# Linear attention's per-batch side work spread over its tiles, and the softmax maxima as further rows of the second scores' operands

**Profiler page.** How to read it: one execution, slowest core, us unless ns; L and a number is a source line. 1 busy time by engine, 2 the same in 40 slices (tenths; PEclk the granted TensorE clock), 3 DMA queues, 4 the chain that set the end, 5 groups by cost and what they waited for, 6 DMA issues and landing times.

```text
span 253.5 us, 7312 instructions
## 1 busy us (share of the span) xinstructions
PE 211.7 (84%) x2828; PEld 137.2 (54%) x2836; DVE 173.6 (69%) x417; ACT 154.2 (61%) x277; POOL 145.0 (57%) x199
## 2 busy tenths in 40 slices
PE   8977889878788795896988898979799899889992
PEld 3644546355555454564666666754466466455661
DVE  4135656876484836749796687947977974999686
ACT  2478765567855574494555555568666578566670
POOL 6830000134565863377258887647789884876771
PEclk9999999999999999897699999999999999999997
DMA  2566200000000000000000000000000010000010
GB/s 44 122 153 172 71 3 3 3 0 3 4 3 0 3 3 0 3 5 0 3 0 3 0 3 0 4 3 1 3 3 1 0 23 4 0 20 3 3 23 21
DMA packets 8396, 4.51 MB, mean 18 GB/s; under 512 B 7556, under 2 KB 7852, under 8 KB 8364
## 3 DMA queue, kind: packets, MB, share of 16 engines
q1 hardware_dynamic: 8364, 4.06, 6.7%
HBM read 3.53 MB, written 0.52 MB: 16 GB/s over the span
## 4 chain that ended last, share of the span: by engine, by line
PE 35%; DVE 27%; issue 12%; ACT 10%; POOL 8%; SPq 6%; DMA 1%; DVEq 0%; POOLq 0%; ACTq 0%
PE bank L1367 33%; DVE shared L1328 2%; POOL stat L349 2%; DVE nmx L1118 2%; POOL oTx L486 1%; DMA w1s<-in_w1r_dram 1%; DVE L L1295 1%; POOL shared L419 1%; ACT early L665 1%; DVE oT L1148 1%; ACT qT L801 1%; ACT oT L650 1%; DVE nmr L1127 1%; DVE shared L958 1%; SPq L238 1%
## 5 line engine op out<-in xcount | busy, mean ns | idle before, releaser
L1367 PE MATMUL bank<-early 64*64 64x256 f32 (+5 forms) x556 | 58.2, 355 | 12.0 <-DVE early L848 3.0
L419 POOL TENSOR_TENSOR shared<-shared 128x512 f16<-128x512 f32 x44 | 51.3, 1165 | 17.2 <-ACT shared L786 14.5
L1367 PEld LDWEIGHTS bank<-early 64*64 64x64 f32 (+3 forms) x556 | 31.1, 127 | 30.4 <-ACT early L552 5.5
L1328 DVE SCALAR_TENSOR_TENSOR shared<-bank,qT 128x512 f32<-128x512 f32 x44 | 29.7, 688 | 12.4 <-ACT qT L801 11.8
L349 POOL TENSOR_TENSOR stat<-stat,neghalf 128x4 f32<-128x4 f32 x14 | 14.2, 1014 | 38.2 <-DVE stat L933 36.4
L786 ACT CAST shared<-shared 128x512 f16<-128x512 f32 x44 | 27.0, 614 | 12.1 <-DVE shared L1328 12.1
L801 ACT ACTIVATE qT<-bank 128x512 f32<-128x512 f32 x44 | 26.3, 597 | 10.5 <-PE bank L1367 10.3
L486 POOL TENSOR_TENSOR oTx<-oT,oTx 128x512 f16<-128x512 f32 x16 | 18.7, 1169 | 21.6 <-ACT oTx L656 21.5
L1367 PE MATMUL bank<-onehot,w3h 128*128 128x512 f16 x88 | 26.3, 380 | 3.6 <-DVE shared L1328 3.5
L1367 PE MATMUL bank<-qT,shared 64*64 64x128 f32 (+1 forms) x320 | 20.7, 337 | 9.1 <-DVE shared L958 5.7
L1367 PE MATMUL bank<-onehot,w1h 128*128 128x512 f16 x88 | 26.2, 380 | 0.3 <-ACT qT L801 0.3
(11 more groups left out here) (235 smaller groups left out, 452.4 us busy)
## 6 DMA issues: line engine op xcount, KB each, us to landing
early<-in_tcn_w_dram SPq DMA_DIRECT2D x2, 320.0 KB, 4.2
w1s<-in_w1m_dram SPq DMA_DIRECT2D x2, 256.0 KB, 3.6
qT<-in_w3m_dram SPq DMA_DIRECT2D x2, 256.0 KB, 3.5
out_dram<-L SPq DMA_DIRECT2D x8, 64.0 KB, 1.7
qw<-in_attn_q_dram SPq DMA_DIRECT2D x4, 64.0 KB, 2.5
hTs<-in_w2m_dram SPq DMA_DIRECT2D x1, 256.0 KB
cos<-in_cos_t_dram SPq DMA_DIRECT2D x2, 96.0 KB, 2.6
sin<-in_sin_t_dram SPq DMA_DIRECT2D x2, 96.0 KB, 2.1
```

Of the source, the lines that this page charges most:

```text
L419: nc.gpsimd.tensor_tensor(hhx[:, i, 1, :], hh[:, u % RING, :], hhx[:, i, 0, :], ALU.subtract).then_inc(S["lo_ready"], 1)
L1328: V_.scalar_tensor_tensor(hh[:, u % RING, :], bank[B_BANK[u % 2]][:, :], HH_SCALE / FFN_SCALE, sil[:, u % 2, :], ALU.mult, ALU.mult).then_ ...
L1367: return nc.tensor.matmul(out_, l_, r_, start=a, stop=z, skip_group_check=skip)
```

**Starting point.**

| | us |
|---|---|
| median of 3 runs | 254.31 (253.91 to 254.62) |
| the profiled execution | 255.38 |
| span in its profile | 253.5 |
| PE busy | 211.7 (84%) |
| DVE busy | 173.6 (69%) |
| ACT busy | 154.2 (61%) |
| POOL busy | 145.0 (57%) |

**Computes.**

```python
h = tok(x)                                   # dilated convolutions, log_softmax
h = h + linear_attention(layernorm(h))
h = h + ffn(layernorm(h))

def linear_attention(s):                     # 8 heads, no softmax
    qs = einsum('bti,hij->bhtj', s, Q)
    Omega = einsum('bhtj,buj->bhtu', qs, s) * tril
    return einsum('bhtu,bhui->bti', Omega, einsum('hij,buj->bhui', E, s))

def ffn(x):                                  # 4 query heads, 2 key heads, 16 channels each
    h = rmsnorm(x, ln1_w)
    q, k, v = rope(h @ wq.T), rope(h @ wk.T), h @ wv.T
    scores = where(causal, q @ k.T / 4, -1e30)
    x = x + (softmax(scores) @ v) @ wo.T
    flat = rmsnorm(x, ln2_w)
    return x + top2_of_8_experts(flat)
```

**Modification.** Three things are changed. In the linear attention the side work of a pair is placed at other tiles, spread over four, with `s` and the outer sums held for each pair instead of in two turns (`sd`, `sTd` and `Ms` with four places). The two inverse roots of the second layer norm, one after the other for pairs 0 to 2, become one call on two columns, as it was already for pair 3. In the softmax attention the transposed maxima are written by ACT into rows 96 to 107 of the query operands, scaled by a selector that leaves each head its three rows, and the key operands have ones in the rows that belong to them; those come from eight copies of POOL. So the second scores contract over 108 rows and the matmuls through `selh` are gone, as is DVE's copy to `nmT`. The last sequence's copy stands ahead of the third exponential of the sequence before it. The last tile's projection and the second pair's transposes for the experts move up by one place in PE's list.

```diff
@@ -20,6 +20,8 @@
 FREED = (1, 0, 0, 1, 2, 1, 2, 2, 3, 3, 3)
 FILLED = (3, 6, 8, 11)
 NEG = -1e30
+ROW_M = 6 * HD
+K_ROWS = ROW_M + 3 * NH
 
 
 ATT_SCALE, FFN_SCALE, HH_SCALE = 64.0, 16.0, 4.0
...
-        selh = sb("selh", [P, NH, P], bf16)
+        headsel = sb("headsel", [P, 4])
         neghalf = sb("neghalf", [P, 4])
...
         shared = sb("shared", [P, 12288])
-        sTd = shared[:, 0:1024].rearrange("p (x t) -> p x t", x=2)
-        Ms = shared[:, 1024:1792].rearrange("p (x b k u) -> p x b k u", x=2, k=3, u=C)
+        sTd = shared[:, 0:2048].rearrange("p (x t) -> p x t", x=PAIRS)
+        Ms = shared[:, 2048:3584].rearrange("p (x b k u) -> p x b k u", x=PAIRS, k=3, u=C)
+        sd = shared[:, 3584:5632].rearrange("p (x a d v) -> p x a d v", x=PAIRS, a=4, d=2)
         om = shared[:, 11264:12288].rearrange("p (a c) -> p a c", a=2)
         rq = shared[:, 8704:9216].rearrange("p (a c) -> p a c", c=P)
 
...
                                               pattern=[[0, NH], [sgn, P]], channel_multiplier=-sgn))
-            link(nc.gpsimd.memset(selh[:, :, :], 1.0))
-            link(nc.gpsimd.affine_select(out=selh[:, :, :], in_=selh[:, :, :], compare_op=ALU.is_ge, fill=0.0, base=0,
-                                         pattern=[[-3, NH], [0, P]], channel_multiplier=1))
-            const(nc.gpsimd.affine_select(out=selh[:, :, :], in_=selh[:, :, :], compare_op=ALU.is_ge, fill=0.0, base=2,
-                                    pattern=[[3, NH], [0, P]], channel_multiplier=-1))
+            def row_select(col, first, fill):
+
+                c_ = headsel[:, col:col + 1]
+                link(nc.gpsimd.affine_select(out=c_, in_=c_, compare_op=ALU.is_ge, fill=fill, base=-first,
+                                             pattern=[[0, 1]], channel_multiplier=1))
+
+            link(nc.gpsimd.memset(headsel[:, 0:3], 0.0))
+            link(nc.gpsimd.memset(headsel[:, 1:2], 1.0))
+            row_select(0, ROW_M + 6, 1.0)
+            row_select(1, ROW_M + 6, 0.0)
+            row_select(2, ROW_M + 9, 1.0)
+            row_select(2, ROW_M + 6, 0.0)
+            row_select(2, ROW_M + 3, 1.0)
+            const(nc.gpsimd.tensor_scalar(headsel[:, 3:4], headsel[:, 2:3], -1.0, 1.0, ALU.mult, ALU.add))
...
 
+            def key_ones(i):
+
+                g4 = slice(4 * i, 4 * i + 4)
+                if i == 0:
+                    pool.wait_ge(S["rstd_ready"], 2)
+                    pool.wait_ge(S["q_ps"], 1)
+                for kv in range(NKV):
+                    nc.gpsimd.tensor_copy(qkT[ROW_M:K_ROWS, g4, NH + kv, :], headsel[ROW_M:K_ROWS, kv:kv + 1].unsqueeze(2)
+                                          .to_broadcast([K_ROWS - ROW_M, 4, P])).then_inc(S["ones_ready"], 1)
+                    pool.wait_ge(S["ones_ready"], 2 * i + kv + 1)
...
                                         .to_broadcast([P, 4, V]), ALU.subtract).then_inc(S["h_ready"], 1)
 
-            def variance2_root(p):
-                inverse_root(12, 11, p, "var2_ready", "rstd2_ready")
-
-            def last_roots():
-
-                g4 = slice(TILES - 4, TILES)
-                pool.wait_ge(S["var2_ready"], PAIRS)
+            def second_roots(p):
+
+                g4 = slice(4 * p, 4 * p + 4)
+                pool.wait_ge(S["var2_ready"], p + 1)
                 nc.gpsimd.tensor_tensor(stat[:, 13:15, g4], stat[:, 11:13, g4],
                                         neghalf[:, 0:4].unsqueeze(1).to_broadcast([P, 2, 4]), ALU.pow) \
                     .then_inc(S["rstd2_ready"], 1)
 
-            def square2_root(p):
-                inverse_root(6, 5, p, "q1_ready", "rinv_ready")
...
                     low_rows(g - 1)
-                if s == 0 and p + 1 < PAIRS:
-                    first_split(p + 1)
-                if s == 0 and p >= 2:
-                    second_split(p - 2)
+                if g == 0:
+                    first_split(1)
+                if g in (1, 2):
+                    key_ones(g + 1)
+                if g == 2:
+                    variance_root(2)
+                if g == 3:
+                    first_split(2)
                 if g == 4:
                     first_h(0)
-                if s == 1 and p:
-                    first_h(p)
-                if s == 2 and p:
-                    variance2_root(p - 1)
-                if s == 3:
-                    if p:
-                        square2_root(p - 1)
-                    if p + 2 < PAIRS:
-                        variance_root(p + 2)
+                    variance_root(3)
+                if g == 5:
+                    first_h(1)
+                if g == 6:
+                    first_split(3)
+                if g == 7:
+                    second_roots(0)
+                if g == 8:
+                    second_split(0)
+                if g == 9:
+                    first_h(2)
+                if g == 11:
+                    second_roots(1)
+                    first_h(3)
+                if g == 12:
+                    second_split(1)
+                if g == 14:
+                    second_roots(2)
+            low_rows(TILES - 1)
             second_split(2)
-            low_rows(TILES - 1)
             pair_parts(1)
-            last_roots()
+            second_roots(3)
             pair_parts(2)
             second_split(3)
             pair_copies(2)
...
-                nc.scalar.copy(qkT[:, g, :, :].rearrange("p a b -> p (a b)"),
+                nc.scalar.copy(qkT[0:96, g, :, :].rearrange("p a b -> p (a b)"),
...
                 p, s = g // 4, g % 4
-                if s == 2 and p + 1 < PAIRS:
+                if g == 2:
+                    q_out(1, 0)
+                o_out(g)
+                if g in (1, 4, 8):
+                    sixteen_turned(g // 4 + 1)
+                    turned_rows(g // 4 + 1)
+                if g == 1:
+                    exponentials(2)
+                    exponentials(3)
+                if g == 2:
+                    q_out(1, 1)
+                    q_out(1, 2)
+                    q_out(1, 3)
+                if g in (9, 13):
+                    h_rows(p - 2)
+                if g in (5, 9):
                     q_out(p + 1, 0)
-                o_out(g)
-                if s == 1 and p + 1 < PAIRS:
-                    sixteen_turned(p + 1)
-                    turned_rows(p + 1)
-                if s == 1 and p >= 2:
-                    h_rows(p - 2)
+                    q_out(p + 1, 1)
+                if g in (6, 10):
+                    q_out(p + 1, 2)
+                    q_out(p + 1, 3)
+                if g in (3, 7, 11):
+                    outer_out(p + 1)
                 if g == 13:
                     first_copies()
-                if s == 2 and p + 1 < PAIRS:
-                    q_out(p + 1, 1)
-                    outer_out(p + 1)
-                    q_out(p + 1, 2)
-                    q_out(p + 1, 3)
-                if g == 2:
-                    exponentials(2)
-                    exponentials(3)
                 if g == 3:
                     act.wait_ge(S["lsum_ready"], PAIRS)
                     nc.scalar.activation(stat[:, 1, :], stat[:, 0, :], ACT.Ln).then_inc(S["ln_ready"], 1)
                 if g >= TILES - 2:
                     stacked(2 * (g - TILES + 2))
                     stacked(2 * (g - TILES + 2) + 1)
-                if g == 11:
+                if g == 12:
                     nc.scalar.activation(warm[:, :], vcol[:, :], ACT.Exp)
 
             def probs(b, u):
...
 
+            def max_out(b):
+
+                act.wait_ge(S["nmT_ps"], b + 1)
+                src = bank[0][ROW_M:K_ROWS, 0:P].bitcast(bf16).rearrange("p (a t) -> p a t", a=2).unsqueeze(2) \
+                    .to_broadcast([K_ROWS - ROW_M, 2, 2, P])
+                for odd in range(2):
+                    r = nc.scalar.mul(qkT[ROW_M:K_ROWS, 2 * b:2 * b + 2, odd:NH:2, :], src,
+                                      headsel[ROW_M:K_ROWS, 2 + odd:3 + odd])
+                r.then_inc(S["nmT_ready"], 1)
+
             h_rows(2)
             second_copies()
+            max_out(0)
             for b in range(B - 1):
                 if b >= 1:
...
                 for u in range(3):
+                    if u == 2 and b == B - 2:
+                        max_out(b + 1)
...
                     stacked(STACK_B[b, 2])
+                if b < B - 2:
+                    max_out(b + 1)
...
 
-            def ln2_b(p):
+            def second_centre(p):
+
+                g4 = slice(4 * p, 4 * p + 4)
+                h_ = h[:, g4, :]
                 if p:
                     dve.wait_ge(S["hr_ready"], p)
...
-            def last_rows():
-
-                g4 = slice(TILES - 4, TILES)
-                dve.wait_ge(S["rstd2_ready"], PAIRS)
-                link(V_.tensor_tensor(xf[:, g4, :], cenB[:, :, :], bc4(stat[:, 13, g4]), ALU.mult))
-                dve.wait_ge(S["hsplit_ready"], PAIRS - 1)
-                V_.tensor_tensor(hrB[:, :, :], xf[:, g4, :], bc4(stat[:, 14, g4]), ALU.mult) \
```

(174 more changed lines are left out.)

22 lines of the change are left out of this document (7 added, 15 removed).

**After the run.** Change in run time: -3.5%.

The changed kernel takes 245.16 us (median of 4 runs, 244.54 to 246.96) against 254.34 us of the kernel before: ratio 0.9652, 95% interval 0.9599 to 0.9705, 9.2 us faster.

What follows compares the result with a forecast made beforehand. PE was taken as nearest to a bound in the softmax attention, though not always the limit, and no engine as full in the linear attention; 254.3 - 4 - 2.5 = 247.8 us, range 243.5 to 253.0.

Steps and rivals of the forecast that it cites:

- 4 us from the softmax attention: Softmax attention: 64 selector matmuls at 0.098 us each save PE 6.3 us, about 4 us kept since PE is not always the limit.
- 2.5 us from the linear attention: Linear attention: joined roots and spread side work gain 2.5 us, while the chain from tile to tile stays.
- some 13 us of idle time: Linear attention: PE idle 2.9 us of 15 in one stretch, 3.95 in the next, some 13 over the stage's 65 us.
- part of the bursts: Linear attention: spreading removes part of PE's waits where a pair's transposes, queries and outer sums stand together; no separate size.
- three POOL calls saved: Linear attention, second layer norm: joining its two inverse roots removes three calls, 3 us of POOL.
- its 9.6 us of writes: Softmax attention: two ACT writes for each of 8 sequences at 0.6 us, 9.6 us, for which ACT has room.
- The strongest way to the other side: Softmax attention: ACT's writes delay second scores 1.2 us each time, 9.6 against 6.3 saved; spread gives nothing: 257.6 us; slower 0.07.

**Why the total was right and its split wrong.**

The forecast was 247.8 us with 243.5 to 253.0 as its range, faster with a chance of 0.87; 245.2 us were measured. It was the sum of two terms, 4 us from the softmax attention and 2.5 us from the linear attention, and both were mis-sized, in opposite directions. That the total came within 2.6 us of the measured time is luck: one error hid a good part of the other.

**The main cause of the measured gain is the linear attention's tiles, and it takes both parts of the new order.** With the maxima's path left as it was, the new places of the side work alone gave 245.07 us against 254.16 us, a ratio of 0.965, the whole gain. Within it, two parts act: the second layer norm with one joined root and its last steps a tile later, and the pair's transposes, queries, outer sums and projection spread over four tiles. With the norm put back into the changed kernel the time was 253.69 us (0.9964 of the kernel before, 0.9937 to 0.9991), and with the norm alone changed in the kernel before it was 253.87 us (0.9982, 0.9957 to 1.0007). Each part alone gave under 1 us by its ratio (1.6 us at the end of the wider interval); together they gave 9.

**Why they do not add up.** DVE's list holds the mask of each tile behind the side work of the tile before, and PE waits for the mask before a tile's outputs. In the kernel before, DVE stood 10.1 us in the tiles for POOL's inverse roots (5.1 and 5.0 us at two lines), and PE stood 5.7 us for masks. At the same tiles PE had a pair's queries and outer sums bunched ahead of the projection that the rotation needs. When only the roots moved, DVE ran on to the rotation and stood there for 6.18 us in one wait for PE, and behind it the norm's last steps and the rotated parts together held one more mask, 5.34 us after the one before it instead of 3.16; when only PE's work was spread, DVE still stood 2.9 and 3.3 us at a time for roots. Whichever obstacle is left still holds the masks up. The Trainium skill, page "TensorE: Matmul & The Clock Gate", gives in its opening table VectorE, ScalarE and GpSimd a strict first-in first-out queue; the traces agree, since in the run with the norm put back the mask came only after a norm step that had stood 2.88 us idle and the rotation behind it. These places are read from the traces; the two runs show that neither part is enough, and not that no other wait has a share.

**The step that failed for this term** was to price the spread by PE's idle time. The prediction took some 13 us of idle time in the stage (its own two stretches, 6.85 us in 30, give 14.8 over 65 us) and kept 2.5 us as "part of the bursts". It named the wait behind a root of 1.01 us, but priced it as three POOL calls saved, and even those were 1.1 us and not 3: six single calls of 1.01 us went and three joined ones of 1.64 us came. The cost was the 10.1 us of DVE idle time with a mask behind it, and the bunch of PE's work behind that. The tiles gained 7.5 us between the two traces, and 8.6 us (57.4 to 48.8) between executions in which the clock did not fall there.

**The step that failed for the other term** was to keep 4 us of the 6.3 us that the 64 selector matmuls were priced at. The maxima's part alone gave 253.71 us, a ratio of 0.9985 (0.996 to 1.001). PE did lose 4.2 us of busy time in the softmax attention (52.05 to 47.89 us), but the stage shortened only from 61.2 to 59.9 us, and by the same 1.35 us from the kernel before to the one with the maxima's part alone. The granted clock was lower in that kernel (0.960 to 0.984, against 0.981 to 0.990), which may hide a part of this in its time. The traces show three places where the saved time meets something else, none of them settled by a time. PE reaches the transposition of the maxima earlier and waits there for DVE's three parts: 1.6 us in five waits, against 0.3 us in one with the maxima as before. It waits 1.3 us for ACT's first writes, against 0.9 us for DVE's copy of the maxima. And for 17.5 us in the middle POOL works without a pause: shortening its copies of rotated parts by 1.5 us came with a stage 1.2 us shorter in one trace, though the times of that kernel (242.7 to 246.06 us) could not be told from those of the changed one. Together these do not account for the whole difference between 4.2 and 1.4 us, and the rest stays open.

The prediction said that ACT has the room for its 9.6 us of writes. That held for the one set: PE waited for it once, for 1.3 us. It is no general room. With the writes doubled, 1.25 us more for each sequence, the kernel took 250.15 us, 5.0 us more than the changed kernel, and PE waited for the writes 6.4 us in six waits, although ACT was busy for only 46.6 of the stage's 59.9 us in the changed kernel. The strongest way to the other side, ACT's writes delaying the second scores of each sequence, was thus one set of writes away; the single set did not do it.

What stays open: which of the spread's places matters most, since the transposes, the queries, the outer sums and the projection were only moved together; and how much of the softmax attention PE's saving would give if DVE's parts of the maxima came earlier. Neither was tried.

**What to carry to other kernels.**

When a loop's critical instruction sits in an in-order queue behind side work, read what that side work waits for and sum those waits; the idle time of the busiest engine understates what moving them can give. Of two waits ahead of the same instruction, taking away one alone can be worth next to nothing, so undo and do alone each part before crediting one: the undo run here would have given the norm the whole gain. Before pricing work taken from an engine, look at what that engine will wait for next: here TensorE ran ahead into VectorE's parts of the maxima. Idle time of the engine that gets added work is no proof of room either: ask how early its result is needed. And do not cut a stage at the ends of one engine's own run and then read its constant length as that engine's hold on the rest; mark the pace by something that every sequence does once.

**What the runs showed of the hardware beyond that.**

**The granted clock.** In the profiled execution of the changed kernel PE was busy for 0.32 of 2 us, and in the 8 us behind that the granted clock was at or near the half level of 1.2 GHz, while PE was busy all the time (the columns are the stretch and its length, the busy times of PE, its weight loads, DVE, ACT and POOL, the granted clock, and the DMA's share and GB/s):

```profile
76.00:78.00 2.00, 0.32 (x8) 0.32 (x12) 1.50 (x3) 0.46 (x1) 1.64 (x2) 1.00 0.00 0
78.00:80.00 2.00, 2.00 (x54) 1.69 (x46) 1.45 (x3) 0.80 (x2) 0.71 (x1) 0.68 0.00 0
80.00:82.00 2.00, 2.00 (x44) 1.72 (x42) 0.00 (x0) 0.89 (x2) 1.45 (x2) 0.50 0.00 0
82.00:84.00 2.00, 2.00 (x25) 1.18 (x17) 0.69 (x1) 0.00 (x0) 0.78 (x2) 0.50 0.03 8
84.00:86.00 2.00, 2.00 (x28) 1.89 (x28) 0.02 (x1) 1.66 (x3) 0.58 (x1) 0.61 0.00 0
```

A kernel that differs only in some shorter POOL copies, later in the softmax attention, has the same lists up to this place and the same gap, and there the clock stayed at 2.4 GHz:

```profile
75.55:77.55 2.00, 0.33 (x8) 0.32 (x12) 1.49 (x3) 0.45 (x1) 1.63 (x2) 1.00 0.00 0
77.55:79.55 2.00, 2.00 (x70) 1.69 (x64) 1.45 (x3) 0.93 (x2) 0.70 (x1) 1.00 0.00 0
```

So did it with the maxima's path as before (0.40 of 2 us busy from 75.21 us, and 1.00 behind it). The same instructions around the same gap thus went on at either level, and the price can be read directly: the tiles took 48.7 us in the execution whose clock stayed up and 51.3 us in the other. The Trainium skill, page "TensorE: Matmul & The Clock Gate", section "What's actually happening", says that the throttled state is the default and that activity releases it; a fall right behind the nearly idle 2 us agrees, and the other two executions show that this gap does not bring the fall each time. Over all executions the mean granted clock was 0.974 to 0.987 for the changed kernel, 0.966 to 0.993 with those copies shortened and 0.988 to 1.000 with the old path of the maxima. Whether the maxima's new path itself leads to a lower clock was not isolated.

**Small writes.** A write of ACT to 12 partitions and 512 columns took 0.67 us, one over 128 partitions and 512 columns 0.60 us: few partitions made it no cheaper.
